# The last key chunk's three products as two matmuls of 256 columns over copied rows

### What does this kernel compute?

```python
Qh = (Q @ W_Q).reshape(B, Lq, H, D_K).transpose(0, 2, 1, 3)
Kh = (K @ W_K).reshape(B, Lk, H, D_K).transpose(0, 2, 1, 3)
Vh = (V @ W_V).reshape(B, Lk, H, D_V).transpose(0, 2, 1, 3)
scores = jnp.einsum('bhqd,bhkd->bhqk', Qh, Kh) / jnp.sqrt(jnp.float32(D_K))
mask = jnp.triu(jnp.full((Lq, Lk), NEG_INF, jnp.float32), k=1)
attn = jax.nn.softmax(scores + mask, axis=-1)
ctx = jnp.einsum('bhqk,bhkd->bhqd', attn, Vh)
out = ctx.transpose(0, 2, 1, 3).reshape(B, Lq, H * D_V) @ W_O
x = Q + out
mu = jnp.mean(x, axis=-1, keepdims=True)
var = jnp.mean(jnp.square(x - mu), axis=-1, keepdims=True)
return (x - mu) * jax.lax.rsqrt(var + LN_EPS) * ln_gamma + ln_beta
```

### What was edited?

The last chunk's 48 spare columns of probabilities, and 48 spare rows of its `vo`, now hold copies of keys 32 to 79 of that chunk, in place of zeros. For the remainder pass the 32 last rows of the probabilities' remainder chunk are a copy of the first 32 rows of its high part. With that, two matmuls of 256 columns give the three products of this chunk: the first has the high probabilities against a slot that holds the high `vo` in rows 0 to 79 and the remainder in the others, the second has the remaining combinations against the other slot, in which rows 80 to 95 are set to zero. GpSimd copies the 48 columns and therefore scales the last head by itself, ahead of the other five; VectorE does it in the last tile. VectorE writes the last chunk's remainders in separate pieces, and at each batch VectorE and GpSimd build the two slots. The fill with zeros is gone.

```diff
@@ -43,6 +43,10 @@
     PW = 2 * LK
     NC = -(-HK // P)
     HKP = NC * P
+    REST = HK - (NC - 1) * P
+    TWICE = P - REST
+    BLOCK = 32
+    assert TWICE == REST - BLOCK and P - BLOCK >= REST and 2 * BLOCK < REST < 3 * BLOCK
     KB = B * LK
     T = LQ // P
     HEADS = [(0, 4), (4, 10), (10, 16)]
...
@@ -214,6 +222,14 @@
         def key_chunk(rows, c):
 
             return rows[:, c * P:(c + 1) * P]
+
+        def doubled(rows):
+
+            return rows[..., HK - TWICE:HK], rows[..., HK:HKP]
+
+        def rest_slot(s):
+
+            return vo[:, s, NC - 1, :]
 
         def a_slot(b, part):
 
...
@@ -370,6 +386,8 @@
                     if g == NT + 1 and not first:
                         pe.wait_ge(y_added, T * b)
                     for c in (2 * g, 2 * g + 1):
+                        if first and c == NC - 1:
+                            pe.wait_ge(vo_padded, 1)
                         for dc in range(ND):
                             at = (c % 2) * D + dc * P
                             last = nc.tensor.transpose(vo_bank[g][:, at:at + P], key_chunk(vo_all[:, ND * b + dc, :], c), ident[:])
...
@@ -398,6 +416,8 @@
                         pe.wait_ge(scaled_dve, NEEDS[j])
                     else:
                         pe.wait_ge(scaled, NS * n + NEEDS[j] + 1)
+                    if j == NT - 1:
+                        pe.wait_ge(padded, n + 1)
                     if after_vo is not None:
                         pe.wait_ge(vo_lo, after_vo + j + 1)
                     else:
...
@@ -410,13 +430,19 @@
             def mix(n, par, after_vo=None):
 
                 for s, done in ((HI, pt_hi), (LO, pt_lo)):
-                    wide = 2 * D if s == HI else D
                     for c in range(NC):
+                        rest = c == NC - 1
                         if c % 4 == 0:
                             pe.wait_ge(done, NT * n + c // 4 + 1)
                         if after_vo is not None and s == HI and c in (0, 2 * (NV - 1)):
                             pe.wait_ge(vo_lo, after_vo + (NV if c else NV - 1))
-                        last = nc.tensor.matmul(o_bank[par][:, 0:wide], pt[par][:, s, c, :], vo_wide[:, c, 0:wide],
+                        if after_vo is not None and rest:
+                            pe.wait_ge(rest_first if s == HI else rest_second, after_vo // NV + 1)
+                        if rest:
+                            moving = rest_slot(s)
+                        else:
+                            moving = vo_wide[:, c, 0:2 * D if s == HI else D]
+                        last = nc.tensor.matmul(o_bank[par][:, 0:moving.shape[-1]], pt[par][:, s, c, :], moving,
                                                 start=(s == HI and c == 0), stop=(s == LO and c == NC - 1))
                 last.then_inc(mixed, 1)
 
...
@@ -526,8 +552,11 @@
             def vo_bank_hi(b, g):
 
                 act.wait_ge(vo_made, NV * b + g + 1)
-                nc.scalar.activation(vo[:, HI, 2 * g:2 * g + 2, :], vo_bank[g][:].rearrange("p (c n) -> p c n", c=2),
-                                     ACT.Copy).then_inc(vo_hi, 1)
+                if g == NV - 1:
+                    out = vo_room[:, 2 * g * 2 * D:].rearrange("p (k n) -> p k n", n=D)[:, 0:4:3, :]
+                else:
+                    out = vo[:, HI, 2 * g:2 * g + 2, :]
+                nc.scalar.activation(out, vo_bank[g][:].rearrange("p (c n) -> p c n", c=2), ACT.Copy).then_inc(vo_hi, 1)
 
             def batch(b, last):
 
...
@@ -652,9 +681,6 @@
 
         @block.vector
         def _(dve):
-            nc.vector.memset(probs[0][:, HK:HKP], 0.0)
-            nc.vector.memset(probs[1][:, HK:HKP], 0.0).then_inc(zeroed, 1)
-
             def minus_hi(out_lo, value, hi):
                 return nc.vector.tensor_tensor(out_lo, value, hi.bitcast(F32), ALU.subtract)
 
...
@@ -728,8 +754,18 @@
             def turned_lo(n, par):
                 for j in range(NT):
                     dve.wait_ge(pt_hi, NT * n + j + 1)
+                    if j == NT - 1:
+                        c = NC - 2
+                        minus_hi(pt[par][:, LO, c, :], t_bank[j][:, 0:P], pt[par][:, HI, c, :])
+                        low = P - BLOCK
+                        minus_hi(pt[par][0:low, LO, c + 1, :], t_bank[j][0:low, P:2 * P], pt[par][0:low, HI, c + 1, :])
+                        return
                     part = [pt[par][:, s, 4 * j:4 * j + T_CHUNKS[j], :].rearrange("p c n -> p (c n)") for s in (HI, LO)]
                     minus_hi(part[LO], t_bank[j][:, 0:T_CHUNKS[j] * P], part[HI]).then_inc(pt_lo, 1)
+
+            def rest_block(par):
+
+                nc.vector.tensor_copy(pt[par][P - BLOCK:, LO, NC - 1, :], pt[par][0:BLOCK, HI, NC - 1, :]).then_inc(pt_lo, 1)
 
             def residual(n, half, par):
 
...
@@ -743,7 +779,7 @@
 
             def statistics(n, par):
 
-                dve.wait_ge(zeroed, 1)
+                dve.wait_ge(consts, 4)
                 dve.wait_ge(bn_done, n + 1)
                 nc.vector.bn_aggr(mean_var[:, par, :], bn_raw[:, par, :]).then_inc(stats_done, 1)
 
...
@@ -754,6 +790,10 @@
                 dve.wait_ge(inverted, NS * n + s + 1)
                 nc.vector.tensor_tensor(view, view, inv_sum[:, par, h0:h1].unsqueeze(2).to_broadcast([P, h1 - h0, LK]),
                                         ALU.mult).then_inc(scaled_dve, 1)
+                if s == NS - 1:
+                    dve.wait_ge(scaled_dve, NS - 1)
+                    once, again = doubled(probs[par])
+                    nc.vector.tensor_copy(again, once).then_inc(padded, 1)
 
             def last_norm(n, half, par):
 
...
@@ -778,7 +818,13 @@
             def vo_bank_lo(b, g):
 
                 dve.wait_ge(vo_hi, (NV - 1) * b + g - 1)
-                vo_low(g)
+                if g < NV - 1:
+                    vo_low(g)
+                    return
+                minus_hi(vo[:, LO, 2 * g, :], vo_bank[g][:, 0:D], vo[:, HI, 2 * g, :])
+                minus_hi(rest_slot(HI)[2 * BLOCK:], vo_bank[g][2 * BLOCK:, D:2 * D], rest_slot(LO)[2 * BLOCK:]).then_inc(rest_lo, 1)
+                dve.wait_ge(rest_lo, b + 1)
+                minus_hi(rest_slot(LO)[P - BLOCK:], vo_bank[g][0:BLOCK, D:2 * D], rest_slot(LO)[0:BLOCK]).then_inc(vo_lo, 1)
 
             def vo_low(g):
                 part = [vo[:, s, 2 * g:2 * g + 2, :] for s in (HI, LO)]
...
@@ -809,6 +855,8 @@
                 turned_lo(n, par)
                 if with_next:
                     max_bank(n + 1, 1 - par, 2, mask_b)
+                rest_block(par)
+                if with_next:
                     invert_bank(n + 1, 1 - par, 1)
                 if early is not None:
                     early()
...
@@ -887,14 +935,41 @@
             nc.gpsimd.memset(eps[:], LN_EPS)
             nc.gpsimd.memset(minus_half[:], -0.5).then_inc(consts, 1)
             pool.wait_ge(consts, 5)
+            nc.gpsimd.memset(ones[:], 1.0).then_inc(rest_set, 1)
+            nc.gpsimd.memset(in_rest[:], 1.0).then_inc(rest_set, 1)
+            pool.wait_ge(rest_set, 2)
+            nc.gpsimd.affine_select(out=in_rest[:], in_=in_rest[:], compare_op=ALU.is_ge, fill=0.0, base=REST - 1,
+                                    pattern=[[0, 1]], channel_multiplier=-1).then_inc(rest_set, 1)
+
+            def scale_heads(par, h0, h1):
+
+                view = probs[par][:, h0 * LK:h1 * LK].rearrange("p (h k) -> p h k", k=LK)
+                return nc.gpsimd.tensor_tensor(view, view, inv_sum[:, par, h0:h1].unsqueeze(2).to_broadcast([P, h1 - h0, LK]), ALU.mult)
 
             def scale_bank(n, par, s):
 
                 h0, h1 = HEADS[s]
-                view = probs[par][:, h0 * LK:h1 * LK].rearrange("p (h k) -> p h k", k=LK)
                 pool.wait_ge(inverted, NS * n + s + 1)
-                nc.gpsimd.tensor_tensor(view, view, inv_sum[:, par, h0:h1].unsqueeze(2).to_broadcast([P, h1 - h0, LK]),
-                                        ALU.mult).then_inc(scaled, 1)
+                if s < NS - 1:
+                    scale_heads(par, h0, h1).then_inc(scaled, 1)
+                    return
+                scale_heads(par, H - 1, H).then_inc(scaled_end, 1)
+                scale_heads(par, h0, H - 1).then_inc(scaled, 1)
+                pool.wait_ge(scaled_end, n + 1)
+                once, again = doubled(probs[par])
+                nc.gpsimd.tensor_tensor(again, once, ones[:, 0:1].to_broadcast([P, TWICE]), ALU.mult).then_inc(padded, 1)
+
+            def rest_rows(b):
+
+                pool.wait_ge(rest_lo, b + 1)
+                high = rest_slot(LO)[0:REST].bitcast(F32)
+                nc.gpsimd.tensor_tensor(rest_slot(HI)[0:REST], high, ones[0:REST].to_broadcast([REST, D]),
+                                        ALU.mult).then_inc(rest_first, 1)
+                pool.wait_ge(rest_set, 3)
+                pool.wait_ge(rest_first, b + 1)
+                edge = rest_slot(LO)[2 * BLOCK:3 * BLOCK]
```

(20 more changed lines are left out.)

### What does the profiler show before the change?

One profiled execution on the slowest core, in us unless ns is written; L12 is line 12 of the kernel. 1 busy time (PEld: TensorE's weight loads), 2 busy tenths in 40 slices (PEclk: granted clock), 3 DMA queues, 4 the chain that ended last, 5 costly groups with the idle time before them and its releaser, 6 DMA issues.

```text
span 304.5 us, 7366 instructions
## 1 busy us (share of the span) xinstructions
PE 296.4 (97%) x1924; PEld 270.4 (89%) x1924; DVE 218.6 (72%) x574; ACT 249.2 (82%) x1227; POOL 215.4 (71%) x331
## 2 busy tenths in 40 slices
PE   7999999999999999999999999999999999999992
PEld 8999898999999988999999998999999989999982
DVE  3777897776666996666666976666668976666684
ACT  4999798988887798888887788899885987878770
POOL 1678733988887547888885777988885576666754
PEclk9999999999999999999999999999999999999999
DMA  7950000111111011111111101111111111111000
GB/s 213 343 176 3 3 0 24 58 43 52 53 52 41 29 55 55 54 52 52 53 52 52 53 22 54 50 38 49 52 52 54 53 53 54 52 51 31 25 31 34
DMA packets 18764, 17.67 MB, mean 58 GB/s; under 512 B 1840, under 2 KB 18736, under 8 KB 18736
## 3 DMA queue, kind: packets, MB, share of 16 engines
q1 hardware_dynamic: 18736, 17.36, 18.6%
HBM read 13.16 MB, written 4.19 MB: 57 GB/s over the span
## 4 chain that ended last, share of the span: by engine, by line
PE 91%; ACT 3%; DVE 2%; issue 1%; POOL 1%; POOLq 0%; DVEq 0%
PE o_bank L419 35%; PE s_bank L388 33%; PE t_bank L407 11%; PE s_bank L299 2%; PE t_bank L299 2%; PE s_bank L305 1%; PE t_bank L328 1%; PE t_bank L375 1%; ACT probs L510 1%; PE o_bank L299 1%; ACT vo_all L494 1%; PE s_bank L328 1%; PE o_bank L375 1%; DVE neg_max L721 1%; PE o_bank L328 1%
## 5 line engine op out<-in xcount | busy, mean ns | idle before, releaser
L510 ACT ACTIVATE probs<-s_bank,neg_max 128x77 f32<-128x77 f32 x512 | 160.1, 348 | 40.6 <-DVE neg_max L721 40.4
L896 POOL TENSOR_TENSOR probs<-probs,inv_sum 128x462 f32<-128x462 f32 (+1 forms) x94 | 85.6, 923 | 54.5 <-DVE inv_sum L726 54.5
L388 PE MATMUL s_bank<-a_room,xt 128*128 128x462 f32 (+1 forms) x576 | 121.1, 355 | 0.0
L510 ACT ACTIVATION_READ_ACCUMULATOR probs<-s_bank,neg_max 128x1 f32 x512 | 116.9, 228 | 0.0
L419 PE MATMUL o_bank<-vo_room,pt 128*128 128x256 f32 (+1 forms) x640 | 115.9, 335 | 0.1
L419 PEld LDWEIGHTS o_bank<-vo_room,pt 128*128 128x128 f32 x640 | 101.3, 188 | 15.0 <-ACT pt L518 0.5
L388 PEld LDWEIGHTS s_bank<-a_room,xt 128*128 128x128 f32 x576 | 94.7, 189 | 5.8 <-issue 0.2
L721 DVE TENSOR_REDUCE neg_max<-s_bank 128x6 f32<-128x462 f32 (+1 forms) x96 | 55.4, 577 | 12.6 <-PE s_bank L388 12.0
L726 DVE RECIPROCAL inv_sum<-exp_sum 128x6 f32<-128x6 f32 (+1 forms) x96 | 17.4, 181 | 52.6 <-ACT probs L510 52.6
L659 DVE TENSOR_TENSOR pt<-t_bank,pt 128x512 fp32r<-128x512 f32 (+1 forms) x96 | 51.6, 593 | 0.0
L518 ACT ACTIVATE pt<-t_bank 128x512 fp32r<-128x512 f32 (+1 forms) x96 | 44.1, 547 | 1.1 <-PE t_bank L407 1.1
(11 more groups left out here) (95 smaller groups left out, 252.0 us busy)
## 6 DMA issues: line engine op xcount, KB each, us to landing
xt_raw<-in_x_t_dram SPq DMA_DIRECT2D x32, 128.0 KB, 2.0
x_res<-in_x_dram SPq DMA_DIRECT2D x32, 128.0 KB, 2.0
out_dram<-o_tile SPq DMA_DIRECT2D x32, 128.0 KB, 1.7
raw_k<-in_L_xattn_W_K_dram SPq DMA_DIRECT2D x4, 256.0 KB, 4.7
raw_q<-in_W_Q_t_dram SPq DMA_DIRECT2D x4, 256.0 KB, 6.3
raw_v<-in_L_xattn_W_V_dram SPq DMA_DIRECT2D x4, 256.0 KB, 6.8
raw_o<-in_L_xattn_W_O_dram SPq DMA_DIRECT2D x4, 256.0 KB, 7.3
ctx_raw<-in_ctx_t_dram SPq DMA_DIRECT2D x1, 308.0 KB, 3.1
```

Source lines behind the costliest of these rows:

```text
L388: last = nc.tensor.matmul(s_bank[s][:, 0:hi - lo], xt[par][:, st, c, :], a_rows[:, bass.ds(a_slot(b, mv) * ND + c, 1), lo:hi].rearrange("p ...
L510: last = nc.scalar.activation(probs[par][:, h * LK:(h + 1) * LK], s_bank[s][:, (h - h0) * LK:(h - h0 + 1) * LK], ACT.Exp, bias=neg_max[:, ...
L896: nc.gpsimd.tensor_tensor(view, view, inv_sum[:, par, h0:h1].unsqueeze(2).to_broadcast([P, h1 - h0, LK]), ALU.mult).then_inc(scaled, 1)
```

### What were the times without the change?

| what | before |
|---|---|
| time, median of 3 runs | 306.0 us (305.9 to 306.1) |
| the profiled execution's own time, and its span | 306.46 us, 304.5 us |
| granted TensorE clock, mean | 0.998 |
| TensorE matmuls busy | 296.4 us (97%) |
| ScalarE busy | 249.2 us (82%) |
| VectorE busy | 218.6 us (72%) |
| GpSimd busy | 215.4 us (71%) |
| chain of waits: TensorE's share | 91% |
| of it `mix` L419, scores L388, transposes L407 | 35%, 33%, 11% |
| GpSimd scaling L896, 94 of them | mean 923 ns |
| GpSimd product with gamma L916, 128x256 | mean 740 ns |
| GpSimd normalising L914, 128x256 | mean 560 ns |

### What was predicted before the run?

The prediction took TensorE to bound the kernel nearly everywhere and summed 306.0 - 3.7 (narrow matmul) + 3.0 (batch changes) + 0.3 (end and small stalls) = 305.6 us, with a range of 304.2 to 307.0.

### Faster or slower?

Run time went up by 1.8%.

The changed kernel takes 311.62 us (median of 5 runs, 311.24 to 312.11) against 305.91 us of the kernel before in the same comparison (305.79 to 306.10). The ratio is 1.0179, with a 95% interval of 1.0167 to 1.0190: by it the kernel is 5.5 us slower (5.7 us between the two medians), where 0.4 us faster was forecast. The clock does not explain this: the two runs of the changed kernel with a granted clock of 0.999 took 311.24 and 311.44 us.

What follows compares the result with a forecast made beforehand.

Steps and rivals of the forecast that it cites:

- TensorE bounds the kernel: Nearly everywhere in the kernel: TensorE is busy for 97% of the span and carries 91% of the chain of waits.
- The gain of 32 x 0.115 = 3.7 us: Mixing line: one matmul per tile goes from 512 columns (392 ns) to 256 (277 ns), 3.7 us less on the path.
- In an ordinary step they have room: Ordinary steps: GpSimd's split scaling and copy of 48 columns, an estimated 0.3 us each, fit before the transposes; little is lost.
- 0.1 us for small stalls elsewhere: Outside the batch changes and the end: small stalls cost 0.1 us.
- 1.0 us at each of three batch changes: First step of each later batch: GpSimd's chain starts 0.7 us later, its last scaling takes 0.3 us more; 3.0 us together.
- 0.2 us at the end: At the end, VectorE's copy follows the last scaling with nothing beside it, costing an estimated 0.2 us.
- a way to slower by which GpSimd's additions make it the bound in the tiles with pieces of keys: Five key-splitting steps in each of three batches cost 0.1 us, each batch change 0.3 more: 308.0 us; slower by over 0.2%: 0.24.

### Why was the prediction wrong?

**The main cause.** The time lost is TensorE's waiting at the four places where a batch begins, for work that the change put on VectorE and GpSimd. With the narrow matmul alone, on the kernel before, the time fell to 303.7 us (ratio 0.9923, 0.9900 to 0.9947), by 2.4 us. With the narrow matmul and only what the change adds at every tile (VectorE's copy of 32 rows and cut subtraction, GpSimd's split scaling and copy of 48 columns) it was 307.8 us; with only what it adds at every batch (VectorE's value bank in three subtractions, GpSimd's two passes) 308.5 us; and with both 311.6 us, each against some 306 us before. So the gain of 2.4 us was real, and some 4.0 us of cost by the tile and 4.8 us by the batch stood against it. Their sum of 8.8 us is near the 7.8 us that the ratios give for both together (1.0179 - 0.9923 = 0.0256 of 306), as each ratio is uncertain by 0.4 to 0.7 us. The traces agree more closely: from the first start of bank-0 scores to the last, the tile part costs 3.5 us, the batch part 4.2 us and both together 7.7 us against the narrow matmul alone (246.8, 247.4, 250.9 and 243.3 us). The rest lies ahead of the first tile, where even the kernel before and the one with the narrow matmul alone, which have the same setup, differ by 0.6 us. Of the 7.7 us, the list of TensorE's waits names 3.9 us for the copy of 32 rows and 1.2 for GpSimd's scaling. The three tiles around a batch change cost 2.15 us more than with the narrow matmul alone, 6.5 us in three. The first batch's start costs 1.1 us more (9.70 + 8.19 us for its first two tiles after, 8.24 + 8.53 with the narrow matmul alone).

**TensorE bounds the kernel.** Right for ordinary tiles, which went from 7.91 to 7.82 us.

**The gain of 32 x 0.115 = 3.7 us.** Right in kind, the term mis-sized. The difference of mean durations of the two forms was used as the difference of the distances between starts. The tile distance fell by 0.09 us, and the narrow matmul alone brought 2.4 us.

**"In an ordinary step they have room", with 0.1 us for small stalls elsewhere.** This step failed most. The step said that GpSimd has time left in an ordinary tile for the split scaling and the copy of 48 columns, 0.3 us each. GpSimd's time was no more than that (0.31 us for the last head, 0.27 for the copy, 0.83 for five heads in place of 0.96 for six, together 0.45 more), and ordinary tiles did not stall for it. But the prediction looked at GpSimd alone in an ordinary tile, and has no term for VectorE's copy. VectorE's copy of 32 rows takes only 0.22 to 0.32 us; the change put it, and with it the signal that TensorE's last two matmuls wait for, behind the third maximum. In the last tile of a batch the mask's addition lies there too, and TensorE waits 0.65 us for the copy, in the next tile 0.54. The second of these waits takes both parts: without the additions per batch the mixing there runs through. The additions per tile cost 4.0 us alone.

**1.0 us at each of three batch changes.** The place was right, and the mechanism in part: GpSimd's chain starts later and the transposes wait. The additions per batch alone lengthened the three tiles by 1.11 us. But the forecast was for the whole change, and with it a batch change costs 2.15 us more, most of it as waits for VectorE's copy (0.65 and 0.54 us) and not for GpSimd (0.40). The delay of the chain was 1.25 us and not 0.7: GpSimd's two passes with their waits take 179.61 - 177.71 = 1.9 us, the second 0.92 us where 0.56 was taken, and with VectorE's three pieces instead of one its second maximum starts 0.75 us later. What was also missed is the first batch, which was given no cost: with the additions per batch alone its first two tiles take 17.67 us, with the narrow matmul alone 16.77.

**0.2 us at the end.** Hardly there: from the last start of bank-0 scores to the end of the span it is 18.6 us after and 18.5 with the narrow matmul alone.

**Why moving the copy did not help.** With the copy ahead of the third maximum the waits for it were gone, and the time stayed at 312.1 us against 306.65 before (ratio 1.0183, the changed kernel's is 1.0179). From a tile's first scaling to the next tile's, GpSimd takes 8.27 us in the tile in which it also splits two pieces of keys, against TensorE's 7.82: 7.96 us of its own and 0.31 of waiting for VectorE's inverse, which stood behind a cast of 0.78 us in place of 0.26. The prediction had a way to slower by which GpSimd's additions make it the bound in the tiles with pieces of keys, at 308.0 us; in the changed kernel it was hidden behind the other waits. So here a wait that the trace names could be taken away without a gain: behind it stood other engines, late by nearly as much. That this tile takes GpSimd longer than TensorE is shown. How much of it is GpSimd's additions and how much VectorE's long cast is not, nor that nothing else holds such a kernel back, since no run had the early copy without the additions per batch.

### What carries over to other kernels?

A copy that narrows a matmul is priced by the wait that it ends, not by its length: read in the tightest tile (here the one with the mask, and the first of a batch) what its engine does just before the signal. Additions on helper engines are judged in the tiles where these engines have the least slack, and the slack of all of them is read together, since taking away one wait uncovers the next. What a narrower matmul brings is the distance between starts, which a kernel with that one edit measures cleanly.

### What did the runs show of the hardware?

Splitting work by partitions did not make it cheaper. VectorE's subtractions of the value bank, from the groups by form, 100 to 250 us, of the kernel with the narrow matmul and only the additions per batch:

```profile
L686 DVE TENSOR_TENSOR vo_room<-o_bank,vo_room 64x256 fp32r<-64x256 f32 x3 | 1.3, 428 | 0.0
L686 DVE TENSOR_TENSOR vo_room<-o_bank,vo_room 32x256 fp32r<-32x256 f32 x3 | 1.3, 418 | 0.1
L686 DVE TENSOR_TENSOR vo_room<-o_bank,vo_room 128x256 fp32r<-128x256 f32 x3 | 1.2, 414 | 0.0
```

32 partitions of 256 elements cost what 128 do, so one subtraction of 512 elements (0.68 us) became three of 0.42. The Trainium skill, page "VectorE: DVE Perf Modes", section "Why `tensor_reduce` can't reduce along partition axis", says that the datapath streams along the free dimension, with each partition an independent lane. The trace agrees.

A cast on VectorE from SBUF to SBUF could take longer beside a pass of GpSimd. VectorE's timeline of the changed kernel has it at the batch change and in the next tile:

```profile
181.07 0.44 DVE L714 CAST xt<-xt_raw 128x256 fp32r<-128x256 f32 x1
...
188.63 0.26 DVE L714 CAST xt<-xt_raw 128x256 fp32r<-128x256 f32 x1
```

The first lies within GpSimd's second pass (180.90 to 181.82), and with that pass left out it took 0.28 us in the same place, as in the kernel before. With VectorE's copy early, the cast that began at 196.09 inside a pass of GpSimd over the keys took 0.78 us and ended 0.15 us after that pass. The Trainium skill, page "SBUF — State Buffer", section "SBUF: two separate sides", says that GpSimd and a VectorE instruction in a two-port mode, or one with two inputs from SBUF, lock a shared pair of ports for a whole instruction, and that the other one blocks fully. The cast of 0.78 us agrees with this. The cast of 0.44 us agrees in direction only: it ended 0.31 us before the pass did, which is not what a full block would show, though the times of GpSimd's spans are rough. No run shows in which mode the cast ran.
